# Stack parts through a scratch in DRAM, new engine orders

### Which function is being tuned?

```python
def _forward(x, y, ...):                       # per sequence: 128 x 256, 16 heads of 16
    h = _ln(x, ln1_g, ln1_b)
    q = (h @ sa_wq + sa_bq).reshape(Bx, Lx, H, HD) * scale
    k = (h @ sa_wk + sa_bk).reshape(Bx, Lx, H, HD)
    v = (h @ sa_wv + sa_bv).reshape(Bx, Lx, H, HD)
    q = _apply_rope(q, cos[:Lx], sin[:Lx])
    k = _apply_rope(k, cos[:Lx], sin[:Lx])
    a = _attn(q, k, v, causal=True).reshape(Bx, Lx, E)
    x = x + (a @ sa_wo + sa_bo)
    ...                                        # the same with k, v from y, not causal: cross attention
    h = _ln(x, ln3_g, ln3_b)
    return x + (jax.nn.gelu(h @ fc1_w + fc1_b) @ fc2_w + fc2_b)

def _L1_xattn_ref(t, h, trans_W, trans_b):     # t: the context y, h: the result above
    attn = softmax(einsum('bsd,btd->bst', h, t))
    cat = concatenate([h, attn @ t])
    return tanh(cat @ trans_W + trans_b) + h
```

### What does the change do?

- `stacks` is gone. Per attention and tile `parts` is written to a scratch in DRAM with two DMAs (`was` the high parts, 256 KB; `wbs` the low parts and the high parts once more, 512 KB), and read back into `stack_t` with two (`fetch`, 512 KB each, with the mask row that the scratch holds from the start). All four are issued by SyncE; ScalarE issues none.
- A fetch starts when both writes have landed; the writes of the next tile start when both fetches have landed. There is one scratch and one `parts` for each attention. SyncE's list has waits for these landings.
- `high_again` on GpSimd (`d_s`, `d_c`) makes the second copy of the high parts in `parts`, 32 times in all; `low_parts` writes its results elsewhere in `parts`; the transposes `trs` and `trc` put q and k in another order.
- The waits of p1 are for one DMA of the half-stack where they were for six.
- The lists of all engines, the banks of PSUM and the order of the set-up are new. Counted step by step, the lists of before and after hold the same steps but for the new ones above, so TensorE's products are the same ones; no filler product is in either.

Of the new lists only a stretch of SyncE's is shown. `zds_`, `ldx_`, `ldxt_` and `store_` are as before.

```diff
-        parts = {c: sb(f"parts_{c}", [P, 4, E], F32R) for c in "sc"}
-        stack_t = {c: sb(f"stack_t_{c}", [P, 2, 2, G, P], F32R) for c in "sc"}
+        scratch = {c: nc.dram_tensor(f"scratch_{c}", (P, 4, 4 * P), F32, kind="Internal").ap() for c in "sc"}
+        parts = {c: sb(f"parts_{c}", [P, 14, P], F32R) for c in "sc"}
+        stack_t = {c: sb(f"stack_t_{c}", [P, PAIRS, 2, P], F32R) for c in "sc"}
...
-                    for qk in range(2):
-                        sp.dma_start(stack_t[c][3:P:4, qk, :, :, :].rearrange("p h g q -> p (h g) q").bitcast(F32),
-                                     extra[:, 2 * i + qk, :].unsqueeze(1).broadcast_to([2 * HD, PAIRS, P]).bitcast(F32)).then_inc(ld["rows"], 16)
+                    row = extra[:, 2 * i:2 * i + 2, :].rearrange("p a q -> p (a q)").unsqueeze(1).broadcast_to([2 * HD, G, 2 * P])
+                    for j in range(KC):
+                        sp.dma_start(scratch[c].rearrange("(x u) a n -> u a x n", x=G)[:, 3, :, 2 * P * j:2 * P * (j + 1)],
+                                     row.bitcast(F32)).then_inc(ld["rows"], 16)
...
-            def stacks(c, half, t, landed):
-
-                for x in (2 * half, 2 * half + 1):
-                    for part, of in enumerate((slice(0, 4, 2), slice(1, 3), slice(0, 4, 3))):
-                        sp.dma_start(stack_t[c][part:P:4, :, half, 2 * (x % 2):2 * (x % 2) + 2, :].rearrange("p a g q -> p a (g q)").bitcast(F32),
-                                     parts[c][32 * x:32 * x + 32, of, :].bitcast(F32)).then_inc(landed[t % 2], 16)
+            def send(c, first, last, landed):
+
+                sp.dma_start(scratch[c][:, first:last, :].rearrange("p a n -> p (a n)"),
+                             parts[c][:, 4 * first:4 * last, :].rearrange("p n q -> p (n q)").bitcast(F32)).then_inc(landed, 16)
+
+            def fetch(c, half, landed):
+
+                rows = scratch[c].rearrange("(x u) a n -> (u a) x n", x=G)
+                sp.dma_start(stack_t[c][:, G * half:G * half + G, :, :].rearrange("p (x n) a q -> p x (n a q)", x=2).bitcast(F32),
+                             rows[:, 2 * half:2 * half + 2, :]).then_inc(landed, 16)
+
+            def was_(t):
+                send("s", 0, 1, wd_sa)
+
+            def wbs_(t):
+                send("s", 1, 3, wd_sb)
 
             def sds0_(t):
-                sp.wait_ge(s["l_s"], t + 1)
                 if t >= 1:
                     sp.wait_ge(s["p2s0"], t)
-                stacks("s", 0, t, sd_s0)
+                fetch("s", 0, sd_s0)
+
+            def sds1_(t):
+                if t >= 1:
+                    sp.wait_ge(s["p2s1"], t)
+                fetch("s", 1, sd_s1)
...
+            def wbc_(t):
+                sp.wait_ge(s["l_c"], t + 1)
+                sp.wait_ge(s["d_c"], t + 1)
+                send("c", 1, 3, wd_cb)
...
+            def sdc1_(t):
+                sp.wait_ge(wd_cb, 16 * (t + 1))
+                sp.wait_ge(wd_ca, 16 * (t + 1))
+                if t >= 1:
+                    sp.wait_ge(s["p2c1"], t)
+                fetch("c", 1, sd_c1)
...
-            sds0_(1); zds_(1); ldx_(6); ldxt_(5); sds0_(2); ldxt_(6); sdc0_(0); zds_(2); ldx_(7); sds0_(3); zdc_(0)
-            ldxt_(7); sdc0_(1); zds_(3); ldxt_(8); ldx_(8); sds0_(4); zdc_(1); ldxt_(9); zds_(4); sdc0_(2); sds0_(5)
...
+            sds1_(0); sds0_(0); sp.wait_ge(sd_s1, 16); sp.wait_ge(sd_s0, 16); sp.wait_ge(s["d_s"], 2)
+            sp.wait_ge(s["l_s"], 2); wbs_(1); was_(1); ldxt_(4); zds_(0); ldxt_(5); sp.wait_ge(wd_sb, 32)
+            sp.wait_ge(wd_sa, 32); sds0_(1); sds1_(1); ldxt_(6); sp.wait_ge(sd_s1, 32); sp.wait_ge(sd_s0, 32)
+            was_(2); sp.wait_ge(s["d_s"], 3); wbs_(2); ldx_(6); zds_(1); wac_(0); wbc_(0); sds0_(2); sds1_(2)
+            sdc1_(0); sdc0_(0); ldxt_(7); sp.wait_ge(sd_s1, 48); sp.wait_ge(sd_s0, 48); wbs_(3); was_(3); ldx_(7)
...
-                        a, b = [stack_t[c][rows, i, half, g, :] for i in ((1, 0) if turned else (0, 1))]
+                        a, b = [stack_t[c][rows, G * half + g, i, :] for i in ((1, 0) if turned else (0, 1))]
...
+            def turned_parts(c, out):
+                for j in range(KC):
+                    for qk in range(2):
+                        w = pe.transpose(out[:, (2 * j + qk) * P:(2 * j + qk + 1) * P], qkf[c][:, (2 * qk + j) * P:(2 * qk + j + 1) * P], ident)
+                return w
...
-                pe.wait_ge(sd_s0[t % 2], 96 * (t // 2 + 1))
+                pe.wait_ge(sd_s0, 16 * (t + 1))
...
-                return subtract(parts[c][:, 1:4:2, :], bank[:, :].rearrange("p (a n) -> p a n", a=2), parts[c][:, 0:4:2, :])
+                low = parts[c][:, 4:14, :].rearrange("p (a r) q -> p a r q", a=2)[:, :, 0:3:2, :]
+                return subtract(low, bank[:, :].rearrange("p (j a q) -> p a j q", j=KC, a=2),
+                                parts[c][:, 0:4, :].rearrange("p (j a) q -> p a j q", a=2))
...
             def l_s_(t):
                 dve.wait_ge(s["h_s"], t + 1)
+                if t >= 1:
+                    dve.wait_ge(wd_sb, 16 * t)
                 low_parts("s", bank("trs", t)).then_inc(s["l_s"], 1)
...
 
-            def stacks(c, half, t, landed):
-
-                for x in (2 * half, 2 * half + 1):
-                    for part, of in enumerate((slice(0, 4, 2), slice(1, 3), slice(0, 4, 3))):
-                        act.dma_start(stack_t[c][part:P:4, :, half, 2 * (x % 2):2 * (x % 2) + 2, :].rearrange("p a g q -> p a (g q)").bitcast(F32),
-                                     parts[c][32 * x:32 * x + 32, of, :].bitcast(F32)).then_inc(landed[t % 2], 16)
-
-            def sds1_(t):
-                stacks("s", 1, t, sd_s1)
-
-            def sdc1_(t):
-                stacks("c", 1, t, sd_c1)
...
             def h_s_(t):
                 act.wait_ge(s["trs"], t + 1)
-                copy(parts["s"][:, 0:4:2, :], bank("trs", t)[:, :].rearrange("p (a n) -> p a n", a=2)).then_inc(s["h_s"], 1)
+                if t >= 1:
+                    act.wait_ge(wd_sa, 16 * t)
+                copy(parts["s"][:, 0:4, :].rearrange("p a q -> p (a q)"), bank("trs", t)[:, :]).then_inc(s["h_s"], 1)
...
+            def high_again(c):
+
+                again = parts[c][:, 5:11, :].rearrange("p (a r) q -> p a r q", a=2)[:, :, 0:3:2, :]
+                return times_one(again, parts[c][:, 0:4, :].rearrange("p (j a) q -> p a j q", a=2)[:, ::-1, :, :].bitcast(F32),
+                                 ones_f[:, :].unsqueeze(2).unsqueeze(3).broadcast_to([P, 2, KC, P]))
+
+            def d_s_(t):
+                pool.wait_ge(s["h_s"], t + 1)
+                if t >= 1:
+                    pool.wait_ge(wd_sb, 16 * t)
+                high_again("s").then_inc(s["d_s"], 1)
+
+            def d_c_(t):
+                pool.wait_ge(s["h_c"], t + 1)
+                high_again("c").then_inc(s["d_c"], 1)
```

More of the change, by code:

```diff
@@ L288, in sdc0_ @@
             def sdc0_(t):
-                sp.wait_ge(s["l_c"], t + 1)
                 if t >= 1:
                     sp.wait_ge(s["p2c0"], t)
-                stacks("c", 0, t, sd_c0)
+                fetch("c", 0, sd_c0)
+            def sdc1_(t):
[4 more added lines that the diff above has]
+                fetch("c", 1, sd_c1)
             def store_(t):
@@ L300, in max_rows @@
                 for i in range(G):
-                    sp.dma_start(stack_t[c][MX:P:D64, 0, :, :, 32 * i:32 * i + 32].rearrange("p h g q -> p (h g) q").bitcast(F32),
-                                 zt[c][32 * i:32 * i + 2, :, :]).then_inc(landed[t % 2], 16)
+                    sp.dma_start(stack_t[c][MX:P:D64, :, 0, 32 * i:32 * i + 32].bitcast(F32),
+                                 zt[c][32 * i:32 * i + 2, :, :]).then_inc(landed, 16)
             def zds_(t):
@@ L323, in _ @@
[L323 to L327, removed]
@@ new lines, in _ @@
+            pe.wait_ge(*setup("b_cq")); qk_(0); pe.wait_ge(*setup("b_out")); pe.wait_ge(*setup("lo_ckv"))
+            kvc_(0); pe.wait_ge(*setup("lo_sv")); vs_(0); pe.wait_ge(s["addqk"], 1); trs_(0)
+            pe.wait_ge(s["xt_lo"], 2); qk_(1); pe.wait_ge(ld["wf1"], 16); pe.wait_ge(s["v_c"], 1); bf1m_(0)
+            pe.wait_ge(s["l_s"], 1); vs_(1); pe.wait_ge(s["addqk"], 2); trs_(1); p1s0_(0)
+            pe.wait_ge(*setup("b_f1")); vcw_(0); pe.wait_ge(s["xt_lo"], 3); vs_(2); p1s1_(0)
+            pe.wait_ge(s["ct_lo"], 2); vcw_(1); qk_(2); pe.wait_ge(s["v_s"], 3); kvc_(1)
@@ new lines, in _ @@
+            pe.wait_ge(s["ct_lo"], 3); vcw_(2); qk_(3); pe.wait_ge(s["addqk"], 3); pe.wait_ge(s["v_c"], 2); trs_(2)
+            p2s0_(0); p2s1_(0); pe.wait_ge(s["exps0"], 1); pe.wait_ge(s["cw"], 3); pvs0_(0)
+            pe.wait_ge(s["exps1"], 1); pvs1_(0); pe.wait_ge(s["tqk"], 4); vs_(3); p1s0_(1); y_s_(0)
+            pe.wait_ge(s["xt_lo"], 5); qk_(4); trx2_(0); p1s1_(1); trs_(3); qc_(0); trc_(0)
+            kvc_(2); p2s0_(1); p2s1_(1); pe.wait_ge(s["ct_lo"], 4); vcw_(3); pe.wait_ge(s["exps0"], 2)
@@ new lines, in _ @@
```

(53 more changed lines are left out.)

608 lines of the change are left out of this document (293 added, 315 removed), and 17 rows, old and new, of tables (BANK_OF, names).

### What did one profiled run look like?

One profiled execution on the slowest core, in us unless ns is written; L12 is line 12 of the kernel. 1 busy time (PEld: TensorE's weight loads), 2 busy tenths in 40 slices (PEclk: granted clock), 3 DMA queues, 4 the chain that ended last, 5 costly groups with the idle time before them and its releaser, 6 DMA issues.

```text
span 548.0 us, 11188 instructions; the slowest of 8 cores (531.0 to 548.0 us)
## 1 busy us (share of the span) xinstructions
PE 467.4 (85%) x4408; PEld 379.7 (69%) x4408; DVE 357.4 (65%) x734; ACT 259.1 (47%) x478; POOL 154.5 (28%) x248
## 2 busy tenths in 40 slices
PE   3666978878799989899989989989898999869784
PEld 2455756666588777787778767877786778758573
DVE  3785476777775859667977787777756675734320
ACT  0223221223248644855395529542945466354543
POOL 0443051223223243315421533143312312311201
PEclk9795688789959999999999999998968899998898
DMA  7951213332405050404141414131312220220000
GB/s 220 322 152 31 68 48 99 79 79 69 117 22 126 17 145 17 127 21 126 41 121 28 129 37 99 32 96 50 78 41 60 69 69 12 59 67 2 16 5 21
DMA packets 45557, 41.31 MB, mean 75 GB/s; under 512 B 9888, under 2 KB 44064, under 8 KB 45120
## 3 DMA queue, kind: packets, MB, share of 16 engines
q1 hardware_dynamic: 30144, 28.00, 18.9%
q10 hardware_dynamic: 15360, 12.60, 9.4%
HBM read 12.51 MB, written 2.10 MB: 27 GB/s over the span
## 4 chain that ended last, share of the span: by engine, by line
PE 34%; DVE 16%; ACT 13%; ACTq 11%; issue 10%; SPq 8%; DMA 6%; POOL 3%; POOLq 0%; DVEq 0%
ACTq L1159 11%; PE sc L417 6%; SPq L279 5%; PE A L390 3%; PE A L391 3%; PE A L392 3%; ACT pt_c L1144 3%; DVE z_s L822 2%; PE C L390 2%; DMA stack_t_s<-parts_s 2%; DVE z_c L822 2%; ACT L1151 2%; DMA tqk<-in_ext 2%; ACT hid_x L1151 2%; PE C L391 2%
## 5 line engine op out<-in xcount | busy, mean ns | idle before, releaser
L417 PE MATMUL sc<-stack_t_s 64*128 64x128 f32 (+1 forms) x512 | 46.0, 302 | 6.4 <-DMA stack_t_s<-parts_s 6.1
L417 PEld LDWEIGHTS sc<-stack_t_s 64*128 64x128 f32 (+1 forms) x512 | 37.0, 204 | 18.6 <-issue 9.5
L417 PEld LDWEIGHTS sc<-stack_t_c 64*128 64x128 f32 (+1 forms) x512 | 34.9, 195 | 20.4 <-issue 16.1
L417 PE MATMUL sc<-stack_t_c 64*128 64x128 f32 (+1 forms) x512 | 43.5, 293 | 5.2 <-DMA stack_t_c<-parts_c 4.8
L822 DVE TENSOR_REDUCE z_s<-sc 128x8 fp32r<-128x1024 f32 x32 | 39.0, 1220 | 13.1 <-PE sc L406 13.0
L822 DVE TENSOR_REDUCE z_c<-sc 128x8 fp32r<-128x1024 f32 x32 | 38.9, 1214 | 10.1 <-PE sc L417 10.0
L1144 ACT ACTIVATE pt_s<-sc 128x1024 f32<-128x1024 f32 x32 | 32.3, 1023 | 22.8 <-PE sc L406 22.7
L1144 ACT ACTIVATE pt_c<-sc 128x1024 f32<-128x1024 f32 x32 | 32.4, 1027 | 11.4 <-PE sc L417 6.8
L1332 POOL TENSOR_TENSOR qkf_s<-tqk,consts 128x512 f32<-128x512 f32 x16 | 20.8, 1299 | 53.1 <-DVE tqk L808 36.2
L1332 POOL TENSOR_TENSOR qkf_c<-tqc,consts 128x256 f32<-128x256 f32 x16 | 13.6, 850 | 66.2 <-DVE tqc L808 66.1
L1338 POOL TENSOR_TENSOR rstd<-rstd,mhalf 128x1 f32<-128x1 f32 x48 | 29.5, 615 | 3.8
(11 more groups left out here) (283 smaller groups left out, 1413.2 us busy)
## 6 DMA issues: line engine op xcount, KB each, us to landing
stack_t_s<-parts_s ACTq DMA_DIRECT2D x96, 64.0 KB, 2.2
stack_t_s<-parts_s SPq DMA_DIRECT2D x96, 64.0 KB, 2.2
stack_t_c<-parts_c SPq DMA_DIRECT2D x96, 64.0 KB, 2.2
stack_t_c<-parts_c ACTq DMA_DIRECT2D x96, 64.0 KB, 2.3
rows_in<-in_x SPq DMA_DIRECT2D x16, 128.0 KB, 2.6
xt_f<-in_x_t SPq DMA_DIRECT2D x16, 128.0 KB, 2.3
rows_in<-in_ctx_t SPq DMA_DIRECT2D x16, 128.0 KB, 2.3
out<-o_out SPq DMA_DIRECT2D x16, 128.0 KB, 2.0
```

The source lines that it names most:

```text
L417: mm = pe.matmul(sc[:, r, g * P:(g + 1) * P], a, b, start=(g == 0), stop=(last and g == G - 1), skip_group_check=True)
```

### How fast was the old version?

| | |
|---|---|
| time before, median of 3 runs | 547.57 us (546.98 to 566.45) |
| profiled execution, its own time | 549.83 us |
| its span (slowest core; others from 531.0) | 548.0 us |
| TensorE busy (PE) | 467.4 us, 85% |
| VectorE busy (DVE) | 357.4 us, 65% |
| ScalarE busy (ACT), DMA issue not counted | 259.1 us, 47% |
| GpSimd busy (POOL) | 154.5 us, 28% |
| DMA packets, bytes | 45557, 41.31 MB |
| DMAs `stack_t` <- `parts` | 384 of 64 KB, 192 from SyncE's queue, 192 from ScalarE's |

### What was predicted before the run?

The prediction took TensorE to bound the kernel over most of its length. From 547.6 us it took 20 for ScalarE issue and 5 for the new order, and added 5 for the first tiles: 528 us, 510 to 558 8 times in 10.

### What happened to the run time?

Slower: a run takes 3.8% more time than it did.

| | before | after |
|---|---|---|
| time, median | 547.43 us (546.98 to 566.45) | 567.24 us (563.29 to 570.89), 4 runs |
| ratio after to before | | 1.0376, 95% interval 1.0328 to 1.0424: slower |
| profiled execution, its span | 549.83 us, 548.0 us | 566.75 us, 565.0 us |
| span, mean of the 8 cores | 538.1 us | 559.0 us (550.0 to 565.0) |
| of it TensorE busy / idle, mean of the 8 cores | 456.7 / 81.4 us | 462.1 / 96.9 us |

The change costs 20 us. On the mean core TensorE stands idle for 15.5 us more, and the same 4408 products take 5.4 us more, at a granted clock of 0.882 to 0.904 where it was 0.903 to 0.941. The last row is worked out from the busy time that the windows view gives for each core over its whole span. In some executions the cores of one die run at a lower granted clock and the time is longer: the ratios leave these out, the medians and ranges have them in.

A forecast was written before the change was run, and what follows sets the result against it.

The forecast's parts named there:

- TensorE bounds the kernel: From 120 to 500 us TensorE is busy 347.6 of 380 us, leaving at most 32.4 us idle time to win.
- The issue time in the chain of waits: ScalarE's queue, 11% or about 60 us of the chain of waits, goes; a third, 20 us, is taken back.
- A hand-over (parts written until the stack has landed) gets 1 to 3 us longer: Per half-stack, 5.9 us becomes 7 to 9 us: two issues, 1.2 us, and two landings of 3 to 4 us each.
- The longer trip is mostly hidden behind other tiles' products: Once several tiles are in flight, the 1 to 3 us extra is mostly hidden; bare in the first two or three.
- The new order is worth some 5 us: Gain term of the sum: the new order of steps takes some 5 us off the kernel's time.
- 5 us are paid for the longer trip in the first tiles: Cost term of the sum: 5 us for the longer trip through DRAM in the first tiles.
- The strongest other side: SyncE stands until landings, others queue behind; 1 us lost on each of 32 hand-overs, about 570 us; slower by over 2%: 0.22.

### Why was the prediction wrong?

The kernel was forecast at 528 us and takes 567.2. The main cause is the first leg of the new trip, the writes of the parts into the scratch in DRAM. With these writes and the waits for them taken out of the kernel after, it takes 546.2 us, 1.0007 of before, and TensorE's idle time goes from 96.9 back to 80.7 us on the mean core, where it was 81.4 before. With the writes left in but waited for by no fetch it takes 560.0 us, 1.0187 of before. So some 10 us of the 20 are the landing of the write standing in each hand-over, and some 10 that the writes are there at all, each give or take 5; of TensorE's idle time 5 us went with the wait and 11 with the writes. Their presence is 24 MB more for a core's DMAs, `parts` held until they have landed, and 64 more issues on SyncE. What each of these three costs was not measured. The traffic shows in loads untouched by the change, which land after 3.4 to 3.9 us with the writes and 2.5 us without them. The held buffer shows in the chain of waits of the kernel whose fetches wait for no write: two landings of a write there, 14.1 us together, hold up ScalarE's next high parts.

- **TensorE bounds the kernel, and its 32.4 us of idle time from 120 to 500 us are all that can be won there.** True as a limit to the gain, and no protection against a loss. In the kernel after, the same stretch of core 4 has 38.6 us of idle time, and the stretch from 60 to 120 us has 15.4 where it had 11.4.
- **The issue time in the chain of waits, 60 us of ScalarE's, gives back a third, 20 us.** This is the step that failed. ScalarE's queue did vanish from the chain, but DMA rose from 6 to 24% of it: queues and DMA were 137 us of the chain before and are 158 us after. A share of the chain says who was last, not what a removal pays, for the data still have to reach the stack. The trace of the kernel before had the smaller figure: TensorE itself waited 10.9 us in all for the two stacks (9.3 on the mean core), little more than half of the 20 us to be won there. With the writes left out, so with ScalarE freed of its issues and only the fetch left of the trip, the kernel is no faster than before (546.2 us). Whatever the free ScalarE and the new order gain there is used up by the rest of the change: the fetch, GpSimd's copies, the new set-up, which alone costs the kernel before 7 us, and a wait of the new orders for the low half in the feed-forward block, 13.2 us on the mean core where it was 5.2. How the gain and the cost divide was not measured.
- **A hand-over (parts written until the stack has landed) gets 1 to 3 us longer, 7 to 9 us for 5.9, by two landings of 3 to 4 us each.** Mis-sized. The fetches land after 4.9 us and the 512 KB writes after 4.4 us in the median, which with two issues of under 0.4 us makes 10 us, and one that the chain passes took 12.6 us from the end of GpSimd's copy to the product. So the hand-over got 4 to 7 us longer. The landing of 64 KB was taken as if only its size would change; the traffic changed with it. Traffic is not all of it: without the writes the fetch still lands after 4.4 to 4.5 us. The Trainium skill ("DMA: Bandwidth & Descriptors", Anatomy of one DMA) gives a DMA issued from GpSimd about 2.0 us fixed and its bytes at 436 GB/s. An estimate from it is 2.2 us for 64 KB and 3.2 us for 512 KB. The trace agrees on the first (2.2 us, though these come from SyncE and ScalarE) and not on the second (4.9 us, at 132 GB/s of the core); the measurement decides.
- **The longer trip is mostly hidden behind other tiles' products.** In the orders of after that is so: 32 hand-overs of at least 4 us more would be over 130 us, and the kernel lost 20. It is the new orders that hide it. The same trip in the orders of before cost 78 us (622.5 us), with TensorE standing 56.3 us for the stacks on the slowest core.
- **The new order is worth some 5 us.** Not shown as a gain. With the transport of before, in which ScalarE has its issues again, the new orders take 621.4 us, and with all twelve DMAs from SyncE 639.7 us. With either transport the other kernel's lists were far slower, so that the worth of an order can't be added to that of a transport.
- **5 us are paid for the longer trip in the first tiles.** The size fits the first hand-over: from the low parts to the first product on the stack it is 11.4 us where it was 7.2. That it is paid only there does not hold, since the writes cost 20 us over the length. A second cost of the start stood in no term of the sum: the new set-up alone makes the kernel before 7 us slower (551.6 us against 544.3). It isn't what set the end: with the set-up of before put back, the kernel after still has 1.034 of the time of before, where it had 1.038.
- **The strongest other side, 570 us by SyncE standing in its queue, 1 us on each of 32 hand-overs.** The time is close, but partly by luck: 32 times 1 us on 547.6 makes 580 us, not 570. The condition came true in part: taking the fetches' waits for landed writes out, and with them SyncE's standing for these, gives about 10 us. How much of this is SyncE standing, with others' DMAs behind it, and how much the longer hand-over was not told apart. The rest comes from the presence of the writes, the traffic and the held buffer, which no step of the prediction had. The forecast priced issue and latency only, and 0.22 was too little for this side.

### What carries over to other kernels?

Few large DMAs in place of many small ones are worth their count only if the path has as many legs as before: a detour through DRAM adds a landing that nothing can overlap within the hand-over, and moves every byte twice. Before counting issue time in a chain of waits as a gain, replace it there by what the data must still wait for, with landings priced under the new load, and look at how long the bounding engine itself waits for those data: that is a nearer guide than a share of the chain (10.9 us here against 60), though it leaves out what the issues delay on ScalarE itself. And when orders and transport change together, try the new transport in the old order and the other way round: here the two mixtures were 78 and 76 us slower than the kernel before, which says at once that the parts can't be summed. To split such a loss, take one leg out whole and then only the wait for it, as was done here with the writes.

### What did the runs show of the hardware?

- A large DMA is cheaper to issue than a small one with strided partitions. The 64 KB DMA into every fourth partition of the stack held SyncE for 607 ns and ScalarE for 622 ns. The tile view of `scratch_c` in the kernel after, 200 to 400 us (min/median/max of the issues in ns, landings in us), has 332 ns for a write (L280, 256 or 512 KB) and 380 ns for a fetch of 512 KB (L286):

```profile
L280 SPq DMA_DIRECT2D scratch_c<-parts_c x14: 319/332/827, 200.1 to 381.7; - x14
L286 SPq DMA_DIRECT2D stack_t_c<-scratch_c x14: 360/380/2801, 205.4 to 396.8; - x14
...
DMA to landing us min/median/max: 2.4/4.8/8.0
```

- A landing depends on the other traffic long before the DMA engines are full. The loads of 128 KB of the input land after 2.3 to 2.6 us at 75 GB/s of a core, 2.5 us at 94 GB/s (the kernel without the writes), and 3.4 to 3.9 us at 132 GB/s, where the queue's packets take 41.8% of the engines' time. The Trainium skill ("DMA: Bandwidth & Descriptors", Latency and other measured facts) puts an access to HBM at 0.2 us on average and 2 us at high load. The traces agree in direction, with up to 1.6 us more for the same load.
- What a product takes follows the granted clock of its own stretch, and a mean over the span hides which products a low stretch hits. From 120 to 200 us, over all cores, a score product took 425 ns on average where 0.50 of full speed (1.2 GHz) was granted and 282 ns at full speed (2.4 GHz) in the kernel after, and 424 and 283 ns without the writes. The kernel without the writes had a mean clock of 0.873 to 0.908 on the 8 cores, below the 0.903 to 0.941 of before, yet TensorE was busy for 458.5 us against 456.7. Two things go with it. Of its 8192 score products 588 lie wholly in stretches at 0.50, as many as before (595; 978 in the kernel after). And in its profiled execution cores 0 to 3 had stretches up to 199 us at 0.81 in place of full speed, in which a score product took 311 ns. One of them, on core 0 (window, length, busy time of the score products, clock, DMA):

```profile
core 0: us, PE busy (x), PEclk, DMA share, GB/s
170.00:198.00 28.00, 6.22 (x80) 0.81 0.14 49
```
